# Softmax row sums: from ScalarE's accumulator to a VectorE reduction, with the middle passes' step list laid out again

## The chip, the cores and the metric

The kernel runs on one core of one Trainium2 chip. The metric is device time in microseconds, the median of several runs. A profiled execution of the kernel before serves as the trace; its span runs from the first to the last instruction. The core has five instruction streams that run side by side and meet only at semaphores: TensorE (PE, matrix multiplications; PEld is its weight load), VectorE (DVE), ScalarE (ACT), GpSimd (POOL) and SyncE (SP, which here only issues DMAs).

## What is computed

Sixteen sequences of 512 tokens with 128 features pass through a state-space layer and then two transformer layers. All matrices are fp32. Cut to what matters here:

```
x = x + layernorm(ssd(layernorm(x)))                 # state-space layer, one chunk of 512 tokens
h0 = layernorm(x)
for l in 0, 1:                                       # two transformer layers
    q, k, v = split(shift_token(h) @ wqkv[l], 3)     # 8 heads of 64
    q, k = rotary(l2norm(q) * qs[l], l2norm(k) * ks[l])
    sim  = (q * 8) @ k^T                             # windows of 64 queries against 128 keys, masked
    attn = exp(sim - max(sim)) / sum(exp(sim - max(sim)))     # softmax over the 128 keys
    h = h + (attn @ v) @ wo[l]
    a, g = split(layernorm(shift_token(h)) @ w1[l] + b1[l], 2)
    h = h + (a * gelu(g)) @ w2[l] + b2[l]
out = x + layernorm(h)
```

The change concerns the `sum(...)` in the softmax: who takes it, and when.

## The kernel before

**Passes.** The work goes in 8 passes of two sequences (z = 0 and 1) each: a first one, six middle ones and a final one. A middle pass holds 754 named steps. They are three threads laid over one another: attention and the state-space layer (list numbers 0 to 320), the MLPs and the output (321 to 425), and the projections to q, k and v (426 to 753). `PASS` is the concatenation of the three threads, and `ORDER` is a list of 754 numbers written out by hand: the sequence in which the steps of a middle pass are issued. The first and the final pass have lists of their own, `FIRST_ORDER` and `FINAL_ORDER`.

**What sets the order.** Each engine's program walks the same list and takes the steps that belong to it: PE 216 steps, ACT 210, DVE 182, POOL 114, SP 32. So an engine runs its steps strictly in list order, and a step that has to wait holds up all that stands behind it on its engine. Between engines only semaphores order the work (`wait_ge` and `then_inc`, one semaphore for each step name). No barrier stands between middle passes. Within one step, where an instruction reads what the one in front of it wrote, DVE, ACT and POOL use `link(...)`: the first instruction raises a chain semaphore and the engine waits for it.

**The softmax chain.** One block is 128 query rows by four heads. Each middle pass has 32 blocks, the whole kernel 256. For a block the steps are:

- `scores` (PE, L748 and L758): masks and q-k products into the PSUM tile `pS`, two blocks at once.
- `smax` (DVE, L1109): the negated row maximum `nmx` of the 128x512 block, one `tensor_reduce`.
- `exp` (ACT, L920): four ACTIVATEs of 128x128, one for each head since the bias `nmx` differs, from `pS` to `probs` in SBUF. Each has `accum_out=sums`, so it also adds up its row; the trace shows this as an ACTIVATION_READ_ACCUMULATOR behind each ACTIVATE.
- `p_rl` (DVE, L1114): `rl = 1 / sums`, 128x4.
- `p_norm` (POOL, L1240): `probs *= rl`.
- `turn_p` (PE, L765): transposes `probs` into `pT`; `p_evac` (ACT, L830) copies it to `probsT`.
- `pv` (PE, L778), `o_evac` (ACT, L830), `wo` (PE, L785) and `wo_add` (DVE, L1123).

The next `scores` waits for the `exp` steps of the block pair in front, since these free `pS`. `exp` waits for the `turn_p` and the `p_rl` of two blocks earlier, since `probs` and `sums` have two slots.

**Around it.** `proj` and `proj_v` (PE, L670 and L678) make q, k and v in the PSUM tile `pQ`; `square` (ACT, L872), `rope` (DVE, L1056 and L1057), `qk_sum` (DVE, L1063 and L1064, a `tensor_reduce` of 128x1024 in SBUF and a linked one of 128x32), `rinv` (ACT), `rope_add` and `qk_scale` (POOL, L1235 and L1249) follow. `proj_v` waits for `rope`, which frees `pQ`. The MLP's `up_g`, `gelu`, `up_a`, `gate` and `down` run on PE (L644, L651, L657), ACT (L866) and DVE (L1037). SP issues `v_shift` and `v_next`, copies of the values within SBUF for `pv`, and the loads and stores.

Of the kernel before, what the change touches and what calls it, by code (L numbers as in the profile page):

```python
# [26 lines left out]
ALU = mybir.AluOpType  # L27
ACT = mybir.ActivationFunctionType
AX = mybir.AxisListType
# [129 lines left out]
def ssd_done(first, z, again):  # L159
# [4 lines left out]


ORDER = [
# [35 lines left out]
]  # L202
FIRST_ORDER = [
# [75 lines left out]
def build(nc, x, w_xproj, dt_bias, a_log, d_skip, wqkv, q_scale, k_scale, wo, ln_g, ln_b, w1, b1, w2, b2, const, out):  # L279
# [9 lines left out]
    with ctx:  # L289
# [90 lines left out]
        nmx = sb("nmx", [P, 2, 4])  # L380
        probs = sb("probs", [P, 2, 4, P])
# [444 lines left out]
        def _(act):  # L826
# [5 lines left out]
            def section(count):  # L832
# [14 lines left out]
                for name, z, layer, arg, n in count.steps():  # L847
# [46 lines left out]
                    elif name == "xn_evac":  # L894
                        act.wait_ge(s_turn_xn, count.so_far("turn_xn"))
                        copy(xnT[:, :], pO[:, :]).then_inc(s_xn_evac, 1)
                    elif name == "bt_evac":
                        act.wait_ge(s_ssd_proj, count.so_far("ssd_proj"))
                        copy(BT[:, :], pS[0:STATE, 0, :]).then_inc(s_bt_evac, 1)
                    elif name == "tok_evac":  # L900
                        act.wait_ge(s_ssd_proj, count.so_far("ssd_proj"))
                        copy(tok[:, :, :],
                             pS[:, 1, 0:BLK * (1 + STATE)].rearrange("p (m f) -> p m f", m=BLK)).then_inc(s_tok_evac, 1)
                    elif name == "dt_log":
                        act.wait_ge(s_dt_abs, count.so_far("dt_abs"))
                        exponentials()
                        link(activation(ez[:, :], nz[:, :], ACT.Exp))
                        activation(lz[:, :], ez[:, :], ACT.Ln, bias=1.0).then_inc(s_dt_log, 1)
                    elif name == "seg_exp":
                        act.wait_ge(s_ssd_seg, count.so_far("ssd_seg"))  # L910
                        exponentials()
                        activation(E[:, :, :], pT[:, :].rearrange("p (m l) -> p m l", m=BLK), ACT.Exp)
                        activation(et[:, :], pO[:, 0:2 * BLK], ACT.Exp).then_inc(s_seg_exp, 1)
                    elif name == "exp":
                        act.wait_ge(s_smax, count.nth("smax", n))
                        act.wait_ge(s_turn_p, count.nth("turn_p", n - 2))
                        act.wait_ge(s_p_rl, count.nth("p_rl", n - 2))
                        exponentials()
                        for h in range(4):
                            last = activation(probs[:, (n - 1) % 2, h, :], pS[:, (n - 1) % 2, h * P:(h + 1) * P], ACT.Exp,  # L920
                                              bias=nmx[:, (n - 1) % 2, h:h + 1],
                                              accum_out=sums[:, (n - 1) % 2, h:h + 1])
                        last.then_inc(s_exp, 1)
                    elif name == "p_evac":
                        act.wait_ge(s_turn_p, count.nth("turn_p", n))
                        act.wait_ge(s_pv, count.nth("pv", (n - 1) // 2))
                        copy(probsT[:, (n - 1) % 2, :, :], pT[:, :].rearrange("p (h t) -> p h t", h=4)).then_inc(s_p_evac, 1)
                    elif name == "o_evac":
                        act.wait_ge(s_pv, count.nth("pv", n))
                        act.wait_ge(s_wo, count.nth("wo", n - 1))  # L930
                        copy(oT[:, :, :], pO[:, :].rearrange("p (c t) -> p c t", c=4)).then_inc(s_o_evac, 1)
# [34 lines left out]
        def _(dve):  # L966
            v = nc.vector

            def section(count):
                def link(ins):  # L970

                    ins.then_inc(s_dve_chain, 1)
                    dve.wait_ge(s_dve_chain, count.next_link())
# [3 lines left out]
                for name, z, layer, arg, n in count.steps():  # L977
# [133 lines left out]
                    elif name == "p_rl":  # L1111
                        dve.wait_ge(s_exp, count.nth("exp", n))
                        dve.wait_ge(s_p_norm, count.nth("p_norm", n - 2))
                        v.reciprocal(rl[:, (n - 1) % 2, :], sums[:, (n - 1) % 2, :]).then_inc(s_p_rl, 1)  # L1114
                    elif name == "wo_add":
                        m = arg
# [179 lines left out]
```

## Time and profile before

| | |
|---|---|
| time, median of 3 runs | 1688.78 us (1687.7 to 1689.86) |
| the profiled execution's own time | 1688.45 us |
| its span, first to last instruction | 1686.6 us |
| mean granted TensorE clock | 0.992 |
| one middle pass | 199 us (loads of the next sequence at 366.0, 565.0, 764.0, 962.9, 1161.8 and 1361.0 us) |
| busy, share of the span | PE 90%, ACT 74%, DVE 69%, POOL 67% |

The span is what the rows below divide; the execution's own time has 1.85 us around it. The share of an engine is an average. What counts for the end is the chain of work that ended last, which the page follows back from the last instruction: at each step to what released it, or to the instruction in front of it on its engine.

### The profile page before, as it was taken

The numbers are of one execution on the slowest core, as the hardware profiler recorded it, in microseconds if no ns is written. First come the engines' busy times: TensorE is split into PE (matmuls) and PEld (weight loads), VectorE is DVE, ScalarE is ACT, GpSimd is POOL, SyncE is SP. The second block draws the span as 40 slices with busy tenths as digits, with TensorE's granted clock in tenths as the row PEclk, the third lists the DMA queues.
The fourth block names the chain that finished last, engine by engine and source line by source line (L and its number), as shares of the span: only waits on it lengthen the run. The fifth ranks groups of instructions, "written<-read, shape, count | busy, mean of one in ns | idle before, by whom it ended". The sixth has DMA issues, their size and how long they took to land.

```text
span 1686.6 us, 43115 instructions
## 1 busy us (share of the span) xinstructions
PE 1515.4 (90%) x14993; PEld 1034.9 (61%) x14993; DVE 1168.5 (69%) x2901; ACT 1246.7 (74%) x3735; POOL 1133.8 (67%) x1124
## 2 busy tenths in 40 slices
PE   3589988999999999999999999999998999989995
PEld 2356655666666666676666666676665756666563
DVE  3566876667776777767777687766787677765663
ACT  1277777977788677886788777896778867877782
POOL 0686776657776597657885577775877569755671
PEclk9999999999999999999999999999999999999998
DMA  4010101101010101101011011100101010110110
GB/s 118 22 27 13 27 20 33 24 14 29 20 37 21 26 20 27 36 11 26 20 36 33 14 23 23 42 21 23 24 20 42 11 27 20 33 29 13 23 30 14
DMA packets 41759, 45.26 MB, mean 27 GB/s; under 512 B 7586, under 2 KB 26572, under 8 KB 41548
## 3 DMA queue, kind: packets, MB, share of 16 engines
q1 hardware_dynamic: 41548, 42.49, 10.6%
q8 instruction: 126, 2.06, 0.5%
q14 instruction: 85, 0.70, 0.1%
HBM read 8.92 MB, written 4.19 MB: 8 GB/s over the span
## 4 chain that ended last, share of the span: by engine, by line
PE 67%; DVE 12%; ACT 9%; issue 7%; POOL 4%; DMA 0%; SPq 0%; PEldq 0%; DVEq 0%; PEld 0%; ACTq 0%; POOLq 0%
PE pQ L670 11%; PE pO L778 7%; PE pQ L678 6%; PE pS L758 6%; PE pO L785 5%; PE pT L765 5%; PE pM L657 5%; ACT probs L920 4%; PE pM L644 4%; PE pM L651 4%; PE pQ L696 3%; PE pS L748 2%; PE pQ L687 2%; DVE rs L1057 2%; DVE rot L1056 2%
## 5 line engine op out<-in xcount | busy, mean ns | idle before, releaser
L1240 POOL TENSOR_TENSOR probs<-probs,rl 128x512 f32<-128x512 f32 x256 | 266.1, 1041 | 235.7 <-DVE rl L1114 235.0
L1235 POOL TENSOR_TENSOR rot<-rot,rs 128x512 f32<-128x512 f32 x256 | 325.4, 1275 | 113.2 <-DVE rs L1057 113.2
L920 ACT ACTIVATE probs<-pS,nmx 128x128 f32<-128x128 f32 x1024 | 362.1, 377 | 19.5 <-DVE nmx L1109 18.6
L1249 POOL TENSOR_TENSOR rot<-rot,rnorm 128x512 f32<-128x512 f32 x256 | 264.7, 1042 | 42.4 <-ACT rnorm L878 40.1
L670 PE MATMUL pQ<-wqkv_s,hT 128*128 128x512 f32 x512 | 267.0, 621 | 12.1 <-ACT qT L830 4.9
L1056 DVE TENSOR_TENSOR rot<-pQ,tab_c 128x512 f32<-128x512 f32 x256 | 175.5, 685 | 70.0 <-ACT sq L872 68.8
L1109 DVE TENSOR_REDUCE nmx<-pS 128x4 f32<-128x512 f32 x256 | 171.8, 684 | 74.5 <-PE pS L758 73.6
L920 ACT ACTIVATION_READ_ACCUMULATOR probs<-pS,nmx 128x1 f32 x1024 | 222.3, 217 | 0.0
L872 ACT ACTIVATE sq<-pQ 128x512 f32<-128x512 f32 x256 | 154.1, 603 | 80.9 <-PE pQ L670 78.2
L830 ACT ACTIVATE probsT<-pT 128x512 f32<-128x512 f32 x256 | 153.9, 601 | 39.7 <-PE pT L765 33.1
L1057 DVE TENSOR_TENSOR rs<-pQ,tab_s 128x512 f32<-128x512 f32 x256 | 174.3, 681 | 0.0
L765 PE MATMUL pT<-cst,probs 128*128 128x128 f32 x1024 | 159.0, 278 | 9.5 <-ACT probsT L830 6.5
L765 PEld LDWEIGHTS pT<-cst,probs 128*128 128x128 f32 x1024 | 118.4, 142 | 72.1 <-issue 52.7
L1063 DVE TENSOR_REDUCE ss<-sq 128x16 f32<-128x1024 f32 x128 | 154.5, 1207 | 6.3 <-ACT sq L872 5.1
L785 PEld LDWEIGHTS pO<-wo_s,oT 128*128 128x128 f32 x1024 | 129.4, 191 | 38.8 <-ACT oT L830 19.3
L678 PE MATMUL pQ<-wqkv_s,hT 128*128 128x512 f32 x256 | 140.0, 629 | 11.6 <-DVE rs L1057 9.4
L778 PEld LDWEIGHTS pO<-probsT,v_even 128*64 128x64 f32 x2048 | 106.3, 137 | 64.9 <-issue 60.0
L778 PE MATMUL pO<-probsT,v_even 128*64 128x64 f32 x2048 | 132.5, 228 | 9.9 <-ACT probsT L830 6.1
L785 PE MATMUL pO<-wo_s,oT 128*128 128x128 f32 x1024 | 137.5, 277 | 1.6 <-ACT oT L830 0.7
L758 PE MATMUL pS<-kT,qT 64*64 64x128 f32 x4096 | 135.8, 271 | 0.0
L758 PEld LDWEIGHTS pS<-kT,qT 64*64 64x64 f32 x4096 | 122.8, 134 | 8.3
L778 PE MATMUL pO<-probsT,v_odd 128*64 128x64 f32 x2048 | 127.1, 222 | 0.0
(132 smaller groups left out, 2954.1 us busy)
## 6 DMA issues: line engine op xcount, KB each, us to landing
v_even<-v_odd SPq DMA_DIRECT2D x224, 128.0 KB, 2.2
xin<-in_L_attn_x_dram SPq DMA_DIRECT2D x17, 256.0 KB, 2.9
out_dram<-outb SPq DMA_DIRECT2D x16, 256.0 KB, 2.6
wqkv_s<-in_L_ffn_wqkv_dram SPq DMA_DIRECT2D x2, 768.0 KB
cst<-const_dram SPq DMA_DIRECT2D x1, 960.0 KB, 4.6
w_s<-in_L_ffn_w_dram SPq DMA_DIRECT2D x2, 341.0 KB
wo_s<-in_L_ffn_wo_dram SPq DMA_DIRECT2D x2, 256.0 KB
w_s<-in_L_ffn_w_dram SPq DMA_DIRECT2D x4, 64.0 KB
```

Of the source, the lines that this page charges most:

```text
L670: mm(pQ[:, a, :], hT[:, m * P:(m + 1) * P], wqkv_s[:, layer, a * INNER:(a + 1) * INNER], start=True, stop=True).then_inc(s_proj, 1)
L678: mm(pQ[:, a, :], hT[:, m * P:(m + 1) * P], wqkv_s[:, layer, 2 * INNER:3 * INNER], start=True, stop=True).then_inc(s_proj_v, 1)
L758: last = mm(pS[a:a + WIN, g, h * P:(h + 1) * P], qT[z][r:r + DH, h, lo:lo + WIN], keys, start=False, stop=h == 3, skip_group_check=True)
L765: last = turn(pT[:, h * P:(h + 1) * P], probs[:, (n - 1) % 2, h, :], ident)
L778: last = mm(pO[g * DH:(g + 1) * DH, c * P + row:c * P + row + WIN], values[:, m, 2 * c + g, :], probsT[:, g, c, row:row + WIN], start=True ...
L785: last = mm(pO[:, 0:D], oT[:, c, :], wo_s[:, layer, c, :], start=c == 0, stop=c == 3)
L920: last = activation(probs[:, (n - 1) % 2, h, :], pS[:, (n - 1) % 2, h * P:(h + 1) * P], ACT.Exp, bias=nmx[:, (n - 1) % 2, h:h + 1], accum_ ...
L1056: v.tensor_tensor(c, x, tab_c[:, layer, m, a, :].unsqueeze(1).to_broadcast([P, HEADS, DH]), ALU.mult)
L1057: v.tensor_tensor(o, swapped[:, :, ::-1, :], signed.unsqueeze(1).to_broadcast([P, HEADS, 2, hf]), ALU.mult).then_inc(s_rope, 1)
L1235: g.tensor_tensor(rot[:, slot, a, :], rot[:, slot, a, :], rs[:, slot, a, :], ALU.add).then_inc(s_rope_add, 1)
L1240: g.tensor_tensor(pair, pair, rl[:, (n - 1) % 2, :].unsqueeze(2).to_broadcast([P, 4, P]), ALU.mult).then_inc(s_p_norm, 1)
L1249: g.tensor_tensor(x, x, scale, ALU.mult).then_inc(s_qk_scale, 1)
```

## The change

Two things change. In the step `exp` the four ACTIVATEs lose `accum_out`, and nothing on ACT makes `sums` any more. In the step `p_rl`, DVE first makes `sums` itself with a `tensor_reduce` (add) over the block's `probs`, 128x512 to 128x4 in SBUF, linked to the `reciprocal` that follows it. `sums`, the semaphores and the waits of both steps stay as they are. Then `ORDER`, the list of the middle passes, is another permutation of the same 754 numbers. `FIRST_ORDER` and `FINAL_ORDER` stay.

```
 ORDER = [
-    321, 0, 426, 318, 1, 427, 428, 2, 320, 3, 429, 5, 433, 430, 431, 4, 319, 322, 6, 323, 9, 7, 324, 437, 434,
-    438, 10, 14, 435, 445, 449, 8, 15, 325, 439, 11, 16, 12, 17, 326, 327, 19, 18, 440, 432, 13, 436, 330, 446,
...
-    315, 742, 747, 424, 316, 750, 749, 752, 425, 751, 753, 317, 423,
+    0, 321, 426, 427, 1, 2, 318, 428, 319, 429, 320, 5, 3, 430, 322, 433, 4, 431, 6, 9, 323, 437, 14, 432, 324,
+    7, 434, 438, 435, 10, 8, 445, 15, 325, 439, 436, 16, 449, 11, 12, 19, 326, 13, 327, 446, 17, 444, 20, 328,
...
+    749, 314, 424, 315, 750, 752, 751, 316, 425, 423, 753, 317, 742,
 ]
...
                         for h in range(4):
                             last = activation(probs[:, (n - 1) % 2, h, :], pS[:, (n - 1) % 2, h * P:(h + 1) * P], ACT.Exp,
-                                              bias=nmx[:, (n - 1) % 2, h:h + 1],
-                                              accum_out=sums[:, (n - 1) % 2, h:h + 1])
+                                              bias=nmx[:, (n - 1) % 2, h:h + 1])
                         last.then_inc(s_exp, 1)
...
                     elif name == "p_rl":
                         dve.wait_ge(s_exp, count.nth("exp", n))
                         dve.wait_ge(s_p_norm, count.nth("p_norm", n - 2))
+                        link(v.tensor_reduce(sums[:, (n - 1) % 2, :], probs[:, (n - 1) % 2, :, :], AX.X, ALU.add))
                         v.reciprocal(rl[:, (n - 1) % 2, :], sums[:, (n - 1) % 2, :]).then_inc(s_p_rl, 1)
```

Counted in the two lists: half of the 754 steps move by at most 4 places, 666 by at most 10, and 23 by more than 30. Of these 23, 19 belong to SP, among them the `store` (549 to 453) and the `load` (337 to 296) of sequence 1; the others are one `x1_copy`, one `sn_stats`, and `resid` (646 to 722) and `ln_stats` (672 to 733) ahead of sequence 0's output. On PE, 84 pairs of its 216 steps change their mutual order; on ACT 83, on DVE 109, on POOL 44. Directly behind the 32 `p_rl` steps on DVE stand, in the old list, `smax` 8 times and `rope` 8 times; in the new one `smax` 4 times and `rope` 10 times.

## Rows read from the trace of the kernel before

**Rows 1.** The page's part 1, busy time by engine, and part 4, the chain.
```profile
PE 1515.4 (90%) x14993; PEld 1034.9 (61%) x14993; DVE 1168.5 (69%) x2901; ACT 1246.7 (74%) x3735; POOL 1133.8 (67%) x1124
PE 67%; DVE 12%; ACT 9%; issue 7%; POOL 4%; DMA 0%; SPq 0%; PEldq 0%; DVEq 0%; PEld 0%; ACTq 0%; POOLq 0%
```

**Rows 2.** Stretches: start:end, length, busy of PE, PEld, DVE, ACT, POOL; clock; DMA.
```profile
565.00:764.00 199.00, 186.91 (x1876) 128.22 (x1876) 145.20 (x360) 156.15 (x468) 141.71 (x140) 1.00 0.11 26
```

**Rows 3.** Chain of waits, 565 to 764: start, length, what; its `p_rl` and `exp` pieces.
```profile
652.45 0.17 DVE rl L1114
...
655.08 0.06 DVE rl L1114
...
666.38 1.16 ACT probs L920 x8
...
667.86 0.82 ACT probs L920 x5
...
673.18 1.15 ACT probs L920 x6
...
689.70 1.25 ACT probs L920 x7
...
690.97 0.04 DVE rl L1114
...
698.76 0.18 DVE rl L1114
...
739.59 1.50 ACT probs L920 x8
...
755.41 0.24 DVE rl L1114 x2
```

**Rows 4.** Instruction groups, 565 to 764: busy us, mean ns, idle before them and releaser.
```profile
L920 ACT ACTIVATE probs<-pS,nmx 128x128 f32<-128x128 f32 x128 | 45.2, 376 | 2.3 <-DVE nmx L1109 2.3
L920 ACT ACTIVATION_READ_ACCUMULATOR probs<-pS,nmx 128x1 f32 x128 | 27.6, 216 | 0.0
L1109 DVE TENSOR_REDUCE nmx<-pS 128x4 f32<-128x512 f32 x32 | 21.5, 684 | 9.2 <-PE pS L758 9.1
L1063 DVE TENSOR_REDUCE ss<-sq 128x16 f32<-128x1024 f32 x16 | 19.3, 1207 | 0.7 <-ACT sq L872 0.7
L1114 DVE RECIPROCAL rl<-sums 128x4 f32<-128x4 f32 x32 | 5.3, 169 | 10.8 <-ACT probs L920 10.4
```

**Rows 5.** Timeline of ACT: start us, length us; one `exp` step and the next one's start.
```profile
666.02 0.36 ACT L920 ACTIVATE probs<-pS,nmx 128x128 f32<-128x128 f32 x1
666.27 0.20 ACT L920 ACTIVATION_READ_ACCUMULATOR probs<-pS,nmx 128x1 f32 x1
666.36 0.37 ACT L920 ACTIVATE probs<-pS,nmx 128x128 f32<-128x128 f32 x1
...
667.29 0.22 ACT L920 ACTIVATION_READ_ACCUMULATOR probs<-pS,nmx 128x1 f32 x1
```

**Rows 6.** Timeline of DVE: the two linked reductions of one `qk_sum` step.
```profile
581.69 1.20 DVE L1063 TENSOR_REDUCE ss<-sq 128x16 f32<-128x1024 f32 x1
582.92 0.19 DVE L1064 TENSOR_REDUCE ssc<-ss 128x16 f32<-128x32 f32 x1
```

**Rows 7.** Waits, 565 to 764: waiting group, releaser, us in total, times, longest us.
```profile
POOL probs L1240 <- DVE rl L1114: 30.3, 16, 6.2
DVE rl L1114 <- ACT probs L920: 10.4, 9, 2.4
PE pQ L678 <- DVE rs L1057: 1.0, 2, 0.8
```

**Rows 8.** Chain of waits in the first and the final pass: first and last `exp` counted.
```profile
85.55 0.41 ACT probs L920 x2
...
1645.15 0.84 ACT probs L920 x5
```

**Rows 9.** Page, part 6: DMA issues, count, KB each, us from issue to landing.
```profile
v_even<-v_odd SPq DMA_DIRECT2D x224, 128.0 KB, 2.2
```

More of the change, by code:

```diff
@@ L920, in section @@
                             last = activation(probs[:, (n - 1) % 2, h, :], pS[:, (n - 1) % 2, h * P:(h + 1) * P], ACT.Exp,
-                                              bias=nmx[:, (n - 1) % 2, h:h + 1],
-                                              accum_out=sums[:, (n - 1) % 2, h:h + 1])
+                                              bias=nmx[:, (n - 1) % 2, h:h + 1])
                         last.then_inc(s_exp, 1)
@@ L1113, in section @@
                         dve.wait_ge(s_p_norm, count.nth("p_norm", n - 2))
+                        link(v.tensor_reduce(sums[:, (n - 1) % 2, :], probs[:, (n - 1) % 2, :, :], AX.X, ALU.add))
                         v.reciprocal(rl[:, (n - 1) % 2, :], sums[:, (n - 1) % 2, :]).then_inc(s_p_rl, 1)
```

70 rows, old and new, of the table ORDER are left out of this document.

## Prediction

> **What bounds the kernel now.** I read the page's busy shares and its chain first [rows 1]. PE is busy 90% of the span and holds 67% of the chain; DVE holds 12%, ACT 9%, POOL 4%, and 7% is issue. So PE sets the pace, and the other engines matter where PE runs dry behind them. The change gives PE no instruction and takes none away: whatever it does, it does through lateness.
>
> Next the stretches. A middle pass is 199 us long and repeats almost exactly, so one pass, 565 to 764 us, stands for all six [rows 2]. In it PE is busy 186.9, ACT 156.2, DVE 145.2 and POOL 141.7 us. PE leaves 12 us visibly empty; ACT has 42.8 us to spare, DVE 53.8.
>
> Last the chain inside that pass, followed in time, for the two steps that the change touches [rows 3]. Six `p_rl` instructions lie on it (four pieces of one, one piece of two) and five `exp` steps: two in a row from 666 to 669 us, then 673, 690 and 740. The chain runs through `p_rl` mostly because DVE takes things in order: behind the reciprocal at 652 and at 655 come `rope` steps that hold up the projection of v, and the ones at 699 and 755 release POOL's `p_norm`. The `exp` steps lie on it because ACT takes things in order, or because `scores` waits for `pS`.
>
> **ACT's part.** Taken away: 4 accumulator reads a step, 32 steps a pass, mean 216 ns [rows 4]. Their full length would be 128 x 0.216 = 27.6 us a pass, but they overlap their neighbours. In one step the ACTIVATE starts at 666.02, its read at 666.27, the next ACTIVATE at 666.36 [rows 5]: 0.34 us from head to head, of which the read takes 0.09. Without it I expect 0.25 from head to head. The step then ends after 3 x 0.25 + 0.37 = 1.12 us in place of 667.29 + 0.22 - 666.02 = 1.49: 0.37 shorter, 32 x 0.37 = 11.8 us a pass and 256 x 0.37 = 95 us in all. The bounds of the gain are 0 (the reads don't set the spacing) and 4 x 0.216 = 0.86 us a step. I take 0.37, since the starts show it.
>
> The Trainium skill (ScalarE: Activation LUTs, "What ACT_TABLE_LOAD costs") gives an ACTIVATE with a pointer bias 280 ns + 0.833 ns an element, and 93 ns of overlap between neighbours. By an estimate from that page the spacing without reads would be 280 + 107 - 93 = 294 ns and not 250; the step would gain only some 0.2 us, and the sum below would grow by 5 x 0.17 x 6, about 5 us. The trace starts the read 250 ns behind its ACTIVATE, so I go by the trace.
>
> **DVE's part.** Added: one `tensor_reduce` of 128x512 to 128x4 from SBUF in each of the 32 `p_rl`. The trace of before does not hold it. Its nearest rows are the row maximum of the same shape out of PSUM, 684 ns, and the SBUF reduction of twice the size, 1207 ns, half of which is 603 [rows 4]. I take 0.68, the same shape; bounds 0.60 and 0.69. The link costs what the linked pair of `qk_sum` shows: the second reduction starts 0.03 us after the end of the first [rows 6]. So the reciprocal comes 0.71 us later than its step begins: 32 x 0.71 = 22.7 us a pass, 256 x 0.71 = 182 us in all. Busy, DVE goes from 145.2 to about 168 us a pass, 84% of 199, where ACT, the busiest beside PE, stood at 78%; ACT drops to about 144.
>
> Nothing is waited for that was not before, but behind the longer step stands all of DVE's queue: in the new list `rope` ten times of 32, `smax`, `gate`, `wo_add` and `sn_stats` four times each. `rope` frees `pQ` for PE's projection, where PE already waits now and then [rows 7]; `wo_add` frees `pO`. POOL waits for `p_rl` in 16 of 32 cases, 30.3 us a pass, and DVE itself waits for `exp` in only 9, 10.4 us [rows 7]. In those 9 the earlier `exp` pays for half of the reduction; in the other 23 DVE was late by itself, and the full 0.71 us goes into its queue. A block's way from scores to normalized rows grows by 0.71 - 0.37 = 0.34 us.
>
> **With the old list** the chain can be corrected in place. Six `p_rl` add 6 x 0.71 = 4.3 us, five `exp` take off 5 x 0.37 = 1.85: +2.4 us a pass. Since any other path can only be longer, this is the least that the old list would lose in a middle pass.
>
> **The new list** moves nearly all steps a little: half of them by at most 4 places. Instructions, their sizes and their sources stay, and the switches between the tables of gelu and exp are 12 a pass in both lists, so the moves cost nothing by themselves; the cover is the other threads' work, as before. It puts `smax`, which starts the next block, behind `p_rl` four times and no longer eight. It can win back what is lost by order. It can't remove the 22.7 us of DVE work. The 19 SP steps that move far are bounded by their own queue: in the new list one `v_shift` stands only one PE step ahead of the `pv` that needs it, but SP doesn't wait for the place in the list, only for its own semaphores, which were raised some hundred steps earlier. I cost the DMAs at nothing; if that cover were gone, one landing of 2.2 us a pass would show in front of a `pv` [rows 9], 13 us over six passes.
>
> I take +2.0 us for a middle pass: between +2.4 (nothing won back) and -1.85 (all six `p_rl` off the chain, ACT's gain kept), close to the first since DVE's queue is the one that fills and other paths than the one corrected are lengthened too. Six passes: +12.
>
> **First and final pass** keep their lists. Their chain holds some 19 `exp` steps (8 and 11, from 85 to 292 and from 1485 to 1646 us) [rows 8] and only 3 `p_rl`: 3 x 0.71 - 19 x 0.37 = -4.9 us at best. At the rate of a middle pass it would be +2.4 each, +4.8. I take 0.
>
> **Sum.** 1688.45 (the profiled execution's own time, 0.3 us under the median of 1688.78) + 12 + 0 = 1700.5 us, +0.7%. A measurement of this kernel can tell about 0.2% from no change.
>
> **Rivals.**
> First, faster: ACT's relief decides. If the new list takes all six `p_rl` of the chain off it, by giving each block a few more steps before its `turn_p`, only the shorter `exp` steps remain: 6 x -1.85 - 4.9 = -16, so 1672 us. For it: DVE has 53.8 us empty a pass and needs 22.7; ACT was the busier one; the new list has on the mean 10.8 PE steps between a block's `scores` and its `turn_p`, the old one 10.2. Against: DVE would then be fuller than any engine but PE has been. It decides from the point where a pass loses less than 0.8 us of the 4.3 by order, as then 6 x (0.8 - 1.85) outweighs what the outer passes may lose.
> Second, far slower: DVE becomes a second bound. If nothing beside PE can be denser than the 78.5% that ACT had, DVE's 168 us need a pass of 214, 6 x 15 = +90 us; halfway there is +45, 1733. For it: in-order queues; against: in the quiet end of the pass DVE has room. The Trainium skill (VectorE: DVE Perf Modes, "Rules for kernel authors") speaks for this one: it calls `tensor_reduce` the slowest of DVE's operations and advises against it on a hot path. In this trace it is no slower than others of its size, but each is still 0.7 us.
> Third, the change doesn't free ACT: the spacing stays 0.34 though the reads are gone. Then only DVE's part is left: 6 x 4.3 plus 3 x 0.71 in the outer passes, +28, 1716.
> Fourth, gain and loss cancel: within 3 us.
>
> **How the numbers follow.** The forecast (+4 to +30 us, 1692 to 1718) 0.36; faster by ACT's relief 0.34; far slower 0.10; ACT not freed 0.04; cancelled 0.16. So faster by over 0.2% 0.34, within 0.2% 0.16, slower 0.50. The likeliest is the forecast, 1700.5. For 8 in 10 the range goes from 1666, a little past the first rival's 1672, as the list may win back more than it loses, to 1728, just under the second rival's time; the bounds of the unknown costs (exp gain 0 to 0.86, reduction 0.60 to 0.69) lie inside it.
>
> **What would show it.** Right: no accumulator reads, 0.25 us between the starts of an `exp` step's ACTIVATEs, ACT's busy time some 95 us lower; a reduction near 0.68 us on DVE, its busy time some 175 to 182 us higher; middle passes of about 201 us; more PE idle behind `rope`, `gate` or `wo_add`, and fewer waits on `exp`. Wrong: middle passes under 199 us with `p_rl` gone from the chain (first rival), or of 204 and more with DVE's share of the chain doubled (second), or a reduction that takes over 0.8 us because GpSimd runs beside it.

## The result: 0.8% slower

| | before | after |
|---|---|---|
| time, median of 5 runs | 1689.63 us (1687.7 to 1689.98) | 1705.01 us (1699.35 to 1705.71) |
| the profiled execution's own time, its span | 1688.45, 1686.6 us | 1705.13, 1703.3 us |
| busy PE, ACT, DVE, POOL | 1515.4, 1246.7, 1168.5, 1133.8 us | 1523.9, 1161.7, 1334.3, 1133.2 us |

The ratio is 1.0081, 95% interval 1.0068 to 1.0095: 15.4 us more between the medians. The forecast was 1700.5 us, range 1666 to 1728. The total came out near it. Its terms did not, and the experiments show by how much. Two of the five runs of the changed kernel took 1699.4 and 1699.6 us, the other three 1705.0 to 1705.7 us; the profiled one is of the longer kind, and no run here tells where the shorter ones save 5 us.

First the page of the changed kernel, parts 1 and 4, to be held against [rows 1]:

```profile
PE 1523.9 (89%) x14993; PEld 1034.4 (61%) x14993; DVE 1334.3 (78%) x3157; ACT 1161.7 (68%) x2711; POOL 1133.2 (67%) x1124
PE 55%; DVE 17%; POOL 12%; issue 8%; ACT 7%; DMA 0%; SPq 0%; PEldq 0%; PEld 0%; ACTq 0%; POOLq 0%; DVEq 0%
```

ACT lost 85 us of busy time and 1024 instructions, DVE gained 166 us and 256. On the chain, PE's share falls from 67 to 55%; DVE and POOL together rise from 16 to 29%. POOL does the same work as before. Part of its growth on the chain is `p_norm`, which gets `rl` later (17 us of the chain before, 48 after); more of it is `rope_add` and `qk_scale` (37 and 82 us).

Next one middle pass: the stretch (columns as in [rows 2]) and the two groups of the softmax (columns as in [rows 4]).

```profile
693.50:893.80 200.30, 187.28 (x1882) 127.38 (x1874) 166.00 (x393) 145.45 (x339) 141.89 (x141) 1.00 0.11 25
```
```profile
L920 ACT ACTIVATE probs<-pS,nmx 128x128 f32<-128x128 f32 x128 | 36.0, 378 | 3.4 <-DVE nmx L1108 3.0 <-PE pT L765 0.3
...
L1113 DVE TENSOR_REDUCE sums<-probs 128x4 f32<-128x512 f32 x32 | 21.7, 678 | 6.3 <-ACT probs L920 6.3
```

The pass is 1.3 us longer than that of [rows 2], with DVE 20.8 us fuller and ACT 10.7 us emptier. The new reduction takes 678 ns.

Now one block, number 15 of the pass, on the timeline (start us, length us, engine, instruction; in brackets the idle time in front and who ended it):

```profile
757.34 2.84 PE L657 MATMUL pM<-w_s,uT 128*128 128x128 f32 x24
757.34 1.14 ACT L920 ACTIVATE probs<-pS,nmx 128x128 f32<-128x128 f32 x4
...
758.51 0.69 DVE L1113 TENSOR_REDUCE sums<-probs 128x4 f32<-128x512 f32 x1 [1.49 <-ACT probs L920]
759.24 0.18 DVE L1114 RECIPROCAL rl<-sums 128x4 f32<-128x4 f32 x1
759.49 1.04 POOL L1240 TENSOR_TENSOR probs<-probs,rl 128x512 f32<-128x512 f32 x1 [2.30 <-DVE rl L1114]
...
760.59 0.42 PEld L765 LDWEIGHTS pT<-cst,probs 128*128 128x128 f32 x4 [0.60 <-POOL probs L1240]
760.59 0.66 PE L765 MATMUL pT<-cst,probs 128*128 128x128 f32 x4 [0.41 <-POOL probs L1240]
```

Four ACTIVATEs in 1.14 us are (1.14 - 0.38) / 3 = 0.25 us from head to head. Then comes a row of waits for one another: DVE for `exp`, POOL for `rl`, PE for `p_norm`. The reduction stands in the middle of it. The 24 matmuls of the MLP's `down` cover most of the row for PE; they end at 760.18, and PE then stands idle for 0.41 us.

Last the pieces of `p_rl` on the chain of that pass, as in [rows 3], with the `exp` of one of them:

```profile
700.81 0.58 DVE sums L1113
...
757.61 0.88 ACT probs L920 x3
...
758.51 0.70 DVE sums L1113
...
823.62 0.60 DVE sums L1113
...
859.41 0.58 DVE sums L1113
...
860.11 0.69 DVE sums L1113
```

Five reductions still lie on it, those of the blocks 2, 15, 23, 25 and 26; of block 15 the `exp` does too. The new list did not take `p_rl` off the chain.

A slip in the part on the kernel before: the attention thread ends at list number 317, and the MLP thread begins at 318.

### The profile page after: what moved, and what is told of

It reads as the page before. It is cut to its first block, busy times and chain, and to the rows that moved or that the text cites. A ratio compares the mean times of both kernels' runs of the same rounds, so it can differ in the third digit from the quotient of the medians.

```text
span 1703.3 us, 42347 instructions
## 1 busy us (share of the span) xinstructions
PE 1523.9 (89%) x14993; PEld 1034.4 (61%) x14993; DVE 1334.3 (78%) x3157; ACT 1161.7 (68%) x2711; POOL 1133.2 (67%) x1124
## 4 chain that ended last, share of the span: by engine, by line
PE 55%; DVE 17%; POOL 12%; issue 8%; ACT 7%; DMA 0%; SPq 0%; PEldq 0%; PEld 0%; ACTq 0%; POOLq 0%; DVEq 0%
PE pQ L670 8%; PE pO L778 6%; PE pT L765 5%; PE pS L758 5%; PE pM L644 4%; PE pO L785 4%; PE pQ L678 4%; PE pM L657 4%; POOL probs L1240 3%; PE pM L651 3%; POOL rot L1249 2%; POOL rot L1235 2%; DVE rot L1055 2%; DVE rs L1056 2%; PE pQ L696 2%
## 5 line engine op out<-in xcount | busy, mean ns | idle before, releaser
L920 ACT ACTIVATE probs<-pS,nmx 128x128 f32<-128x128 f32 x1024 | 289.5, 379 | 25.8 <-DVE nmx L1108 22.7
L670 PE MATMUL pQ<-wqkv_s,hT 128*128 128x512 f32 x512 | 272.5, 629 | 10.7 <-ACT qT L830 4.3
L1113 DVE TENSOR_REDUCE sums<-probs 128x4 f32<-128x512 f32 x256 | 173.6, 678 | 57.2 <-ACT probs L920 56.0
L678 PE MATMUL pQ<-wqkv_s,hT 128*128 128x512 f32 x256 | 137.7, 620 | 12.8 <-DVE rs L1056 12.5
```

Source lines behind the costliest of these rows:

```text
L670: mm(pQ[:, a, :], hT[:, m * P:(m + 1) * P], wqkv_s[:, layer, a * INNER:(a + 1) * INNER], start=True, stop=True).then_inc(s_proj, 1)
L678: mm(pQ[:, a, :], hT[:, m * P:(m + 1) * P], wqkv_s[:, layer, 2 * INNER:3 * INNER], start=True, stop=True).then_inc(s_proj_v, 1)
```

## The experiments

For each run I also took the pass lengths out of its trace: from the first copy into `hT` (`shift_hi` on DVE) of one middle pass to that of the next, mean of the second to the fifth pass. "First" is the time up to the first such copy of the middle passes, "final" from the first copy of the final pass to the end. Before: 199.0 a pass, first 289.5, final 202.4. After: 200.4, 293.9, 206.6. The ratios are against runs of the kernel before on the same chip.

### The sums alone, the old list

The changed kernel with before's `ORDER`.

> The edit of exp and p_rl alone, with the old list of the middle passes. First theory (DVE's longer p_rl is late in its in-order queue, and the new list wins part of it back): the middle passes lose at least the 2.4 us each that the corrected chain gives, against 1.35 in the changed kernel; with the 8.6 us of the first and final pass, 23 us or more over before, 1712 or more. Rival (the new list itself is what costs in the middle passes, the sums are hidden there): middle passes of 199 us, only the outer 8.6 us remain, 1698.

Measured: 1738.38 us, ratio 1.0302 (1.0284 to 1.0319); 206.6 us a pass. The sums cost 7.6 us a pass under the old list, three times the 2.4 that the corrected chain gave as the least. The rival, passes of 199 us, is out. The chain of this kernel:

```profile
PE 46%; DVE 21%; POOL 13%; issue 12%; ACT 6%; DMA 0%; SPq 0%; DVEq 0%; PEld 0%; PEldq 0%; POOLq 0%; ACTq 0%
```

### The list alone, the old sums

Before's kernel with the changed `ORDER`.

> The new list of the middle passes with ScalarE's accumulation kept and no reduction on VectorE. First theory: the outer passes are as before (288 and 203 us); the middle passes stay within 1 us of 199, as the list was only rearranged locally: 1686 to 1695. Rival (the list is what costs): middle passes of 200.3 us or more as in the changed kernel, 1697 or more.

Measured: 1725.41 us, ratio 1.022 (1.0206 to 1.0234); 204.8 us a pass. The first theory missed. The rival holds by its "or more" alone: it took the list's cost to be that of the changed kernel, and the list alone costs 5.8 us a pass, more than list and sums together (1.4). Its chain, and PE's wait for `exp` (waiting group, releaser, us in total, times, longest):

```profile
PE 60%; ACT 19%; DVE 10%; issue 8%; POOL 2%; DMA 0%; SPq 0%; ACTq 0%; PEldq 0%; PEld 0%; DVEq 0%; POOLq 0%
```
```profile
PE pS L748 <- ACT probs L920: 18.7, 26, 3.3
```

ACT holds 19% of the chain, 9% in before; the wait of `scores` for `exp` was 9.4 us in 8 waits there. Under the new list the longer `exp` is in PE's way more often. So each of the two lists fits its own instructions and fits the other's badly.

### The outer passes with accumulation

```
                    accum_out=None if 0 < count.section < PASSES - 1 else sums[...]
...
    if 0 < count.section < PASSES - 1:
        link(v.tensor_reduce(sums[...], probs[...], AX.X, ALU.add))
```

> The changed kernel, but its first and final pass keep ScalarE's accumulation and have no reduction. First theory: first pass back to 288.4 and final to 203.3 us, middle passes as in the changed kernel, so 8.1 us over before: 1697. Rival (the outer passes lose because of the seam with the new list, not because of their own sums): 1705 as in the changed kernel.

Measured: 1694.13 us, ratio 1.0037 (1.0023 to 1.0051); 199.9 us a pass, first 292.9, final 201.1. Against the changed kernel's 1.0081 the first and the final pass are worth 0.44%, 7.4 us, by the two intervals somewhere between 4 and 11. They do lose by their own sums: in the seven kernels whose outer passes accumulate (before and six of the experiments) the final pass takes 200.6 to 202.5 us, with the reduction 206.6 and 206.2.

The first pass is not so clear, since its length differs between kernels whose first pass is the same program: 289.3 to 293.8 us in the same seven. Stretches of it in before and in this kernel (columns as in [rows 2], the granted clock third from the end):

```profile
60.00:90.00 30.00, 20.48 (x143) 12.12 (x145) 24.27 (x52) 13.79 (x44) 18.65 (x18) 1.00 0.13 31
```
```profile
60.00:90.00 30.00, 22.92 (x119) 12.70 (x117) 22.86 (x48) 11.76 (x34) 15.09 (x15) 0.89 0.13 31
```

The same instructions got a granted clock of 1.00 in one run and 0.89 in the other, part of the stretch at the lower of its two levels (1.2 and not 2.4 GHz), and fewer matmuls were through (143 and 119). PE had been busy 11.9 of the 30 us ahead of it in both. In the seven kernels the length goes with this clock: 289.3 to 290.5 us at 0.97 to 1.00, 291.8 at 0.94, 292.9 at 0.89 (twice), 293.8 at 0.83. The changed kernel had 0.94 there and took 293.9 us. So of the 4.4 us by which its first pass is longer than before's, about half is the clock that its profiled run got, and some 2 us are left for the sums.

### No sums at all, the old list

Before without `accum_out`; `sums` is set to 1 once, so the softmax's denominator is left out.

> Old lists; no row sums at all: no accumulation on ScalarE, no reduction, the sums stay at 1 (the normalization divides by 1, which leaves out the softmax denominator). It prices ScalarE's relief alone. First theory: 5 exp steps of a middle pass's chain get 0.37 us shorter and 19 of the outer passes', so about 16 us less than before at most, 1673 to 1683. Rival (ScalarE's relief is off the path): 1689.

Measured: 1670.65 us, ratio 0.9897 (0.9883 to 0.9911), 17.4 us less than before's 1688.1 and a little more than the 16 expected at most; 197.0 us a pass, final 198.2. That is the price of the accumulation: 2.0 us a middle pass where 5 x 0.37 = 1.85 was expected, and 4.2 us in the final pass where its 11 `exp` steps on the chain gave 4.07. It also says what the reduction costs under the old list: 206.6 - 197.0 = 9.6 us a pass. The chain of before, without the reductions, gave 6 x 0.71 = 4.3 for it. The chain of the kernel that has them, the one with the sums alone, gives more: 14 of the 32 lie on it in the middle pass from 708.9 to 915.4 us (two of the 14 pieces here), and 14 x 0.71 = 9.9.

```profile
711.80 0.70 DVE sums L1113
...
899.25 0.60 DVE sums L1113
```

### No sums at all, the new list

The changed kernel without its reduction, `sums` set to 1.

> The new list with no row sums at all: no accumulation, no reduction, the sums stay at 1 (the softmax denominator is left out). It prices the reduction under the new list. First theory (the new list holds room for 0.7 us behind each exp, so the reduction is mostly covered): middle passes of 197 to 199 us, so the 32 reductions cost 1 to 3 us of a pass of 200.3, against 9.5 under the old list (206.5 against 197.0). Rival (the new list only gives the whole pass less other waiting, and the reduction costs as much as before): middle passes of about 191 us.

Measured: 1676.93 us, ratio 0.9925 (0.9913 to 0.9938); 198.0 us a pass. Under the new list the 32 reductions cost 200.4 - 198.0 = 2.4 us a pass (1.9 by the kernel with accumulating outer passes). That fits the first theory. The five on the chain of the changed kernel give 5 x 0.71 = 3.6, an upper bound: taking work away wins no more than stands on the chain, and less where another path takes over. Without any sums the old list is the better one, by 1 us a pass.

The accumulation costs 204.8 - 198.0 = 6.8 us a pass under the new list, against 2.0 under the old one. The chains show it: in before's, five `exp` steps of a middle pass lie on it, in that of the kernel with the list alone 18 (703.6 to 908.6 us; two of the pieces here), and 18 x 0.37 = 6.7.

```profile
705.80 0.93 ACT probs L920 x6
...
722.86 1.51 ACT probs L920 x7
```

### Six blocks on the chain, six off it, and four exp steps

Before, but in the middle passes the blocks of a set have the reduction and no accumulation; the three kernels differ in the set alone.

```
                    accum_out=None if 0 < count.section < PASSES - 1 and n in (1, 3, 15, 16, 25, 26) else sums[...]
...
    if 0 < count.section < PASSES - 1 and n in (1, 3, 15, 16, 25, 26):
        link(v.tensor_reduce(sums[...], probs[...], AX.X, ALU.add))
```

> The kernel before, but in the middle passes the six blocks whose p_rl lies on the chain of before (1, 3, 15, 16, 25, 26 of 32) get their sums from the VectorE reduction and have no accumulation. First theory (place on the chain decides): 6 x 0.71 - 0.37, about +3.9 us a middle pass, 23 us over before, 1712. Rival (VectorE's load decides, wherever it is added): 6/32 of the 7.4 us that all blocks cost under the old list, +1.4 us a pass, 1697.

Measured: 1707.16 us, ratio 1.0108 (1.0095 to 1.0122); 201.75 us a pass, +2.7; the first and the sixth, which that mean leaves out, are 4.2 and 4.5 us longer than before's.

> As the run with the six blocks on the chain, but with six blocks of which neither p_rl nor exp lies on the chain of before (6, 9, 11, 18, 20, 22). First theory: 0 to +0.5 us a middle pass, 1688 to 1691. Rival (VectorE's load decides): +1.4 us a pass, 1697, the same as with the six on the chain.

Measured: 1703.1 us, ratio 1.0075 (1.0062 to 1.0088); 200.9 us a pass, +1.9.

> The kernel before, but in the middle passes the four blocks whose exp lies on the chain and whose p_rl doesn't (13, 29, 30, 31) get their sums from the VectorE reduction and have no accumulation. First theory: 4 x 0.37, about 1.5 us less a middle pass, 9 us under before, 1679 to 1684. Rival (VectorE's load decides): 4/32 of 7.4, +0.9 us a pass, 1694.

Measured: 1687.92 us, ratio 0.999 (0.9981 to 0.9999); 198.8 us a pass, -0.2.

Neither theory holds. A place on the chain counts: six blocks on it cost more than six off it. But the six on it cost 2.7 and not 3.9 us, and six that lie nowhere on it cost 1.9 us all the same. The chains of these three kernels, each in one middle pass, show where the reductions came to lie. Six on before's chain, six off it, four `exp` steps:

```profile
699.88 0.70 DVE sums L1115
...
708.39 0.69 DVE sums L1115
...
765.45 0.69 DVE sums L1115
...
862.21 0.69 DVE sums L1115
...
865.48 0.58 DVE sums L1115
```
```profile
735.70 0.60 DVE sums L1115
...
809.90 0.69 DVE sums L1115
...
818.60 0.61 DVE sums L1115
```
```profile
866.98 0.61 DVE sums L1115
...
870.94 0.61 DVE sums L1115
```

Of the six off before's chain three lie on the chain of their own kernel, those of the blocks 9, 20 and 22, and 3 x 0.71 = 2.1, near the 1.9 measured. Of the last kernel's four two do, 29 and 30; with the 1.5 us that its shorter `exp` steps take off, 2 x 0.71 - 1.5 = -0.1, near the -0.2 measured. Of the six on before's chain five still do, without 16: 5 x 0.71 - 0.37 = 3.2. So the price of an `exp` off the chain holds, and other paths lie so close behind the chain that an added reduction soon makes one of them the longest. Why the six on the chain cost still less than 3.2 was not tried; in front of the pair at 755 us the chain of before holds a piece of 0.47 us that it can't explain, which may be a wait for the `exp` that got shorter.

### The reduction behind the reciprocal

Without sums (the denominator is left out again), and with the same length of DVE work behind the instruction that releases POOL:

```
    v.reciprocal(rl[...], sums[...]).then_inc(s_p_rl, 1)
+   v.tensor_reduce(spare[...], tab_c[:, 0, :, :, :].rearrange("p m a f -> p m (a f)"), AX.X, ALU.add)
```

> Old lists, no sums (they stay at 1, the softmax denominator is left out), and in each p_rl a tensor_reduce of the same 128x512 shape over a constant table into a spare tile, behind the reciprocal that releases POOL and not in front of it. So VectorE's queue gets the whole length of the reduction, but the block's own way to p_norm does not. First theory (lateness in VectorE's queue, what stands behind p_rl): most of the 9.5 us that the reduction costs a middle pass under the old list remains, 203 to 206 us a pass. Rival (the block's own way to turn_p is what gets late): 197.5 to 199.5 us a pass.

Measured: 1707.1 us, ratio 1.0122 (1.0104 to 1.014); 202.0 us a pass.

> The same under the new list of the middle passes: no sums, and the reduction over a constant table behind the reciprocal. Base without reduction 198.0 us a pass, with the reduction in front 200.1 to 200.5. First theory (queue): 199.5 to 200.5. Rival (the block's own way): 198.0 to 198.7.

Measured: 1684.22 us, ratio 0.998 (0.9967 to 0.9993); 198.4 us a pass.

Under the old list neither expectation holds: the cost splits in two, 5.0 us by DVE's queue, and 4.6 us more when the reduction also stands in the block's own way. Under the new list, where the rival's 198.0 to 198.7 holds, it is 0.4 and 2.0 (1.5 by the kernel with accumulating outer passes). PE's weight loads show both halves. Each pair of rows is PE's wait for `p_norm` and for `rope` over the whole span. Before:

```profile
PEld pQ L678 <- DVE rs L1057: 29.1, 54, 1.9
...
PEld pT L765 <- POOL probs L1240: 16.1, 42, 2.1
```

Old list: without sums, with the reduction behind (its lines are one or two higher), with it in front:

```profile
PEld pQ L678 <- DVE rs L1056: 29.3, 56, 1.9
...
PEld pT L765 <- POOL probs L1240: 21.5, 54, 2.0
```
```profile
PEld pQ L679 <- DVE rs L1057: 45.1, 62, 1.9
...
PEld pT L766 <- POOL probs L1242: 20.8, 54, 1.9
```
```profile
PEld pT L765 <- POOL probs L1240: 64.6, 88, 1.9
...
PEld pQ L678 <- DVE rs L1056: 44.0, 62, 1.9
```

New list: without sums, with the reduction behind, with it in front (the changed kernel):

```profile
PEld pT L765 <- POOL probs L1240: 23.7, 43, 1.6
...
PEld pQ L678 <- DVE rs L1056: 21.9, 32, 1.9
```
```profile
PEld pT L766 <- POOL probs L1242: 23.5, 46, 1.9
...
PEld pQ L679 <- DVE rs L1057: 22.4, 33, 1.9
```
```profile
PEld pT L765 <- POOL probs L1240: 48.0, 80, 1.8
...
PEld pQ L678 <- DVE rs L1056: 22.6, 32, 1.9
```

DVE's queue shows in the wait for `rope`: under the old list it goes from 29 to 45 us, whether the reduction stands behind or in front; under the new list it stays at 22. The block's own way shows in the wait for `p_norm`: it rises only when the reduction stands in front, from 21 to 65 us under the old list and from 24 to 48 under the new one. So the new list wins back the loss behind `rope` nearly whole, and half of that in front of `turn_p`. Which moves in it do so stays open: on the mean 5.5 PE steps lie between `exp` and `turn_p` in the old list and 5.9 in the new one, 1.2 and 1.4 between a `rope` and the `proj_v` that waits for it.

### The new list, with accumulation for four blocks

The new list, accumulating outer passes, and in the middle passes accumulation for the four blocks 2, 23, 25 and 26 and the reduction for the others.

> New list in the middle passes; there the four blocks 2, 23, 25 and 26, whose p_rl with its reduction lies on the chain of the changed kernel, take ScalarE's accumulation, the other 28 the reduction; the outer passes accumulate as before. First theory (place on the chain decides, at the strength that the six blocks on the chain showed, some 0.45 us each): 1.2 to 1.8 us less a middle pass than 200.1, so 198.3 to 198.9, 1683 to 1687, under the kernel before. Rival (each accumulation costs as much as it saves under this list, 4.8 us for 32): 199.5 to 200.1, 1690 to 1694.

Measured: 1692.93 us, ratio 1.0025 (1.0015 to 1.0034); 199.5 us a pass, 0.4 less than with the reduction everywhere. The gain lies short of the first theory and the time just inside the rival's: it is better than the changed kernel and does not reach the kernel before. Of all kernels that compute the sums, the one with four blocks changed under the old list, at 0.999, comes nearest to an improvement, and that is less than 0.2%.

## Why the prediction came out right in sum and wrong in its terms

That the total came out near is luck: +12 us were forecast for the six middle passes and 0 for the outer ones, and +8 and +7.4 were measured.

A middle pass, us, by list and by who takes the sums:

| | none | ACT accumulates | reduction behind | reduction in front |
|---|---|---|---|---|
| old list | 197.0 | 199.0 (before) | 202.0 | 206.6 |
| new list | 198.0 | 204.8 | 198.4 | 200.4 (after) |

- **ACT's part held.** Expected 0.25 us from head to head, measured 0.25. The Trainium skill's rule (ScalarE: Activation LUTs, "What ACT_TABLE_LOAD costs"), by which 294 ns was estimated, is off for this form on this chip: the trace disagrees with its 93 ns of overlap, since records of 378 ns start 250 ns apart, and the measurement decides. ACT's busy time fell by 85 us, expected 95. The relief on the path, -1.85 us a pass, measured -2.0 under the old list; in the final pass -4.07 against -4.2.
- **DVE's durations held.** The reduction takes 678 ns (650 to 687 over all 256), expected 680; the reciprocal starts 0.04 us behind its end. Busy time +166 us, expected +175 to +182. GpSimd beside it does not lengthen it.
- **The least loss under the old list was the first failing step.** I took +2.4 us a pass, called the least, as if it were the size: 7.6 measured. The reductions alone were put at 6 x 0.71 = 4.3 us and cost 9.6. The chain of waits is one of several nearly equal paths. Taking all accumulations away gave what the chain said; adding reductions beside it gave twice as much, and of the six blocks off the chain three came to lie on the new one. Nor is the corrected chain a safe least: the six blocks on it cost 2.7 us in four of the six passes, where it gives 3.9.
- **What the new list wins back was the second.** I gave it 0.4 of 2.4 us a pass; it wins back 6.2 of 7.6. The reason given for the small gain, that DVE's queue is the one that fills, fails too: the new list covers the queue (0.4 us), and what stays is mostly the block's own way (2.0). That PE, ACT, DVE and POOL steps move by four places at the median says nothing of what the moves are worth: the same small moves cost 5.8 us a pass when the accumulation stays. The two errors nearly cancel: +2.0 a pass was forecast, +1.4 measured, +8 over six passes in place of +12.
- **The outer passes were the third.** I took 0, with bounds of -4.9 and +4.8; they lose 7.4 us by the kernel with accumulating outer passes, and by the traces some 2 in the first and 4 to 6 in the final pass: above the upper bound, though the intervals (4 to 11) do not exclude it. Their list was not rearranged. Three `p_rl` on their chain were counted; on that of the changed kernel lie 8 reductions in the first pass and 11 in the final one, and in the final pass alone the reductions cost 206.6 - 198.2 = 8.4 us.
- **The waits.** I expected more idle time of PE behind `rope`, `gate` and `wo_add`. Behind `rope` the matmuls' own waits go from 9.4 to 12.5 us, the weight loads' from 29.1 to 22.6; the growth is behind `p_norm`. DVE's waits for `exp` fell as expected, from 100.4 to 56.0 us in all.
- **The rivals.** ACT's relief is real, 17.4 us without any sums, and the reduction eats it: the first rival needed `p_rl` off the chain, and five are still on it. DVE as a second bound, at 83% of a pass, did not come to 1733 us, since the new list covers its queue; under the old list, where the queue costs 5.0 us a pass, the time is 1738 us, with DVE no fuller (77% of the span against 78%). The third rival is out by the 0.25 us between the starts, the fourth by the 15 us. The rule of the Trainium skill (VectorE: DVE Perf Modes, "Rules for kernel authors") that advises against `tensor_reduce` on a hot path calls it the slowest of DVE's operations. The trace agrees that it costs here, 2.4 us a pass, but by its place and not by its length: it takes 678 ns, and the `tensor_tensor` of 128x512 in `rope` 681 to 685.
- **Open:** which moves in the new list cover the queue and half of the block's own way, and why the six blocks on the chain cost less than even their own kernel's chain gives.

## What to carry to other kernels

In a kernel whose order is laid out by hand over in-order engines, the price of an edit can't be read from the edit or the list alone: take the four corners (old and new list, old and new instructions), as here +7.6 and +5.8 us a pass apart and +1.4 together. The chain of waits priced well what was taken out of the kernel that it belongs to (`exp`: 1.85 for 2.0 us a pass under the old list, 6.7 for 6.8 under the new one; the reductions: 9.9 for 9.6 under the old list, and 3.6 for 2.4 under the new one), and badly what was added to it, since the paths beside it are nearly as long. So price added work on the chain of the kernel that has it, and take that as a bound. And before work is moved from one engine to another, look where it lands: an accumulation that cost 2 us a pass inside `exp` became a step of its own between `exp` and the instruction that PE waits for.

## What the runs showed of the hardware that was not expected

An accumulator read with a record of 217 ns holds up the next ACTIVATE by only 0.09 us (0.34 against 0.25 us from head to head): the records of one engine overlap, and the spacing of starts is the price. And the first pass's granted clock: the same program got between 0.83 and 1.00 in seven runs between 60 and 90 us, and its length differed by up to 4.5 us, more than half of what the changed sums cost the first and the final pass together.
